# First stage of a fused two-layer transformer kernel: order of GpSimd's and VectorE's preparations and of the first loads

**Profiler page.** The page is one execution under the profiler, slowest core; times in us unless marked ns, Lnnn a source line. Parts: engine busy times, 40 slices in busy tenths (PEclk is TensorE's granted clock), DMA queues, the critical chain, the costliest instruction groups (busy, mean ns, idle before and its releaser), DMA issues.

```text
span 410.0 us, 6762 instructions; the slowest of 8 cores (405.4 to 410.0 us)
## 1 busy us (share of the span) xinstructions
PE 347.0 (85%) x2725; PEld 201.1 (49%) x2725; DVE 251.3 (61%) x439; ACT 165.5 (40%) x227; POOL 78.4 (19%) x150
## 2 busy tenths in 40 slices
PE   0599957999899899989979999998977599999834
PEld 0355534544334343436767776586643344544533
DVE  1755697888898993063316723436369488882563
ACT  1163412566666668871101132213320357668112
POOL 4648160041101024221130200001000000000064
PEclk9999995999999999999989999998896599999968
DMA  6251000010000602008653400000020000000001
GB/s 185 62 148 53 2 2 2 4 31 16 18 2 19 180 10 64 15 1 232 159 200 117 115 0 2 0 2 0 0 53 0 3 3 2 3 4 2 0 2 51
DMA packets 14909, 18.09 MB, mean 44 GB/s; under 512 B 4269, under 2 KB 10221, under 8 KB 14878
## 3 DMA queue, kind: packets, MB, share of 16 engines
q1 hardware_dynamic: 13214, 15.48, 13.5%
q0 software_dynamic: 1664, 2.17, 2.2%
HBM read 15.22 MB, written 0.66 MB: 39 GB/s over the span
## 4 chain that ended last, share of the span: by engine, by line
PE 66%; DVE 13%; ACT 7%; DMA 5%; issue 4%; POOL 3%; SPq 1%; POOLq 0%; DVEq 0%; ACTq 0%
PE psum L1080 11%; DVE tops L1124 8%; PE psum L1486 7%; PE psum L1067 7%; PE psum L1023 7%; PE psum L883 7%; ACT prob L1101 6%; PE psum L1046 5%; PE psum L900 4%; PE psum L927 4%; PE psum L1504 4%; PE psum L1286 3%; DMA x<-in_x 2%; DMA inverses<-den 2%; DMA qT<-topT 1%
## 5 line engine op out<-in xcount | busy, mean ns | idle before, releaser
L1101 ACT ACTIVATE prob<-psum 128x1024 f32<-128x1024 f32 (+3 forms) x128 | 110.3, 892 | 91.9 <-PE psum L1067 90.8
L1124 DVE TENSOR_REDUCE tops<-psum 128x2 f32<-128x1024 f32 (+3 forms) x120 | 132.9, 1149 | 23.5 <-PE psum L1046 23.1
L1080 PE MATMUL psum<-prob,val 128*32 128x512 f32 (+7 forms) x640 | 61.6, 465 | 0.9 <-ACT prob L1101 0.9
L1046 PE MATMUL psum<-kT,qT 64*128 64x512 f32 (+3 forms) x288 | 59.4, 439 | 3.1 <-DVE tops L1124 1.9
L1067 PE MATMUL psum<-qT,kT 64*128 64x512 f32 (+7 forms) x320 | 57.5, 399 | 2.5 <-DVE tops L1124 1.5
L480 POOL TENSOR_SCALAR shifted<-moments 128x1 f32<-128x1 f32 (+2 forms) x23 | 5.5, 238 | 189.6 <-DVE moments L467 189.1
L1023 PE MATMUL psum<-later_keys,eyes 64*128 64x256 bf16 (+2 forms) x288 | 29.4, 286 | 9.8 <-DVE tops L1124 4.9
L1023 PE MATMUL psum<-earlier_queries,eyes 64*128 64x128 bf16 (+2 forms) x384 | 28.1, 226 | 9.8 <-DMA qT<-topT 6.6
L1046 PEld LDWEIGHTS psum<-kT,qT 64*128 64x128 f32 x288 | 28.6, 204 | 15.6 <-ACT prob L1101 6.1
L1386 ACT ACTIVATE prob<-psum 128x256 f32<-128x256 f32 x22 | 8.5, 384 | 64.7 <-PE psum L1486 64.7
L1067 PEld LDWEIGHTS psum<-qT,kT 64*128 64x128 f32 x320 | 28.5, 193 | 12.4 <-DVE tops L1124 7.1
(11 more groups left out here) (115 smaller groups left out, 411.8 us busy)
## 6 DMA issues: line engine op xcount, KB each, us to landing
prob<-in_w_in SPq DMA_DIRECT2D x14, 256.0 KB, 3.2
prob<-in_w_down SPq DMA_DIRECT2D x14, 128.0 KB, 3.8
w_qkv<-in_w_qkv SPq DMA_DIRECT2D x2, 768.0 KB, 8.2
w_qkv<-in_w_in SPq DMA_DIRECT2D x6, 256.0 KB, 4.3
x<-in_x SPq DMA_DIRECT2D x2, 512.0 KB, 6.4
norm<-heads POOLq DMA_DIRECT2D x32, 32.0 KB, 1.8
scratch<-in_w_down SPq DMA_DIRECT2D x8, 128.0 KB, 4.4
normT<-inverses POOLq DMA_DIRECT2D x4, 256.0 KB, 5.1
```

Source lines behind the costliest of these rows:

```text
L1046: last = nc.tensor.matmul(psum[:, slot_bank(s) + half, (a - a0) * keys:(a - a0 + 1) * keys], qT[halves[half], g, qc, a, j * P:(j + 1) * P] ...
L1080: last = nc.tensor.matmul(accs[h * VW:(h + 1) * VW, k % 2, q0 - qc * C:C], val[:, g, kb, h * VW:(h + 1) * VW], prob[:, v % PROBS, h // 2, ...
L1101: nc.scalar.activation(prob[:, v % PROBS, a0:a0 + per, :, 0:q1 - q0].rearrange("p a h q -> p h a q"), psum[:, slot_bank(s):slot_bank(s) + ...
L1124: nc.vector.reduce_max(tops[:, k, 0 if masked else 1, :, a0:a0 + per, j], psum[:, slot_bank(s):slot_bank(s) + 2, 0:per * keys] .rearrange( ...
```

**Starting point.**

| what, before | us |
|---|---|
| median of the runs | 413.47 |
| the profiled execution, its own time | 411.8 |
| its span on the slowest core (core 4) | 410.0 |
| spans of the 8 cores | 405.4 to 410.0 |
| TensorE busy, of the span | 347.0 (85%) |
| TensorE's first transposes start | 13.38 |
| TensorE's first products start | 16.51 |
| TensorE's second half transposes start | 21.83 |
| x, first half: issued, VectorE's statistics start | 0.73, 4.61 |
| x, second half: issued, VectorE's statistics start | 2.25, 11.25 |
| w_qkv issued | 2.72 |
| b_v issued | 3.27 |

**Computes.**

```python
x = x + _layernorm(_L0_attn_ref(_layernorm(x), w_qkv, b_qkv, w_out, b_out))      # causal, 16 heads of 16
x = x + _layernorm(_L0_ffn_ref(_layernorm(x), topk_idx, topk_weight, ...))       # 16 experts, first 256 tokens
x = x + _layernorm(_L1_attn_ref(_layernorm(x), w_qkv, b_qkv, w_proj, b_proj))    # with ALiBi
x = x + _layernorm(_L1_ffn_ref(_layernorm(x), weight, bias))                     # binarised weight
# x: (4, 1024, 256) fp32
def _layernorm(x, axis=-1, eps=1e-05):
    m = jnp.mean(x, axis=axis, keepdims=True)
    v = jnp.var(x, axis=axis, keepdims=True)
    return (x - m) / jnp.sqrt(v + eps)
```

**Patch.** The queue issues w_qkv ahead of x's second half, and the value biases b_v behind both, with the masks. VectorE normalises the first half before it takes the moments of the second. GpSimd fills `val` with ones first, then takes the first root, then builds the selection table, then takes the second root.

```diff
--- before.py
+++ after.py
@@ -546,8 +546,8 @@
         x_own_arrived = sem(n + "x_own_arrived")
         t["x_own_arrived"] = x_own_arrived
     early = [(t["ident"], io["ident"]), (t["b_qk"], io["b_qk"])]
-    weights = [(t["w_qkv"][:, 0], io["w_qkv"][:, 0]), (t["b_v"][:], io["b_v"])]
-    masks = [(t["ident_b"][:], io["ident_b"])]
+    weights = [(t["w_qkv"][:, 0], io["w_qkv"][:, 0])]
+    masks = [(t["b_v"][:], io["b_v"]), (t["ident_b"][:], io["ident_b"])]
     for half in range(2):
         here = slice(ROWS * half, ROWS * half + ROWS)
         masks += [(t["eyes"][here], io["ident_b"].rearrange("(e p) c -> p e c", e=2)),
@@ -586,8 +586,8 @@
                 if u == 0:
                     for dst, src in early:
                         sp.dma_start(dst[:], src).then_inc(early_loaded, 16)
-            for dst, src in weights:
-                sp.dma_start(dst, src).then_inc(weights_loaded, 16)
+                    for dst, src in weights:
+                        sp.dma_start(dst, src).then_inc(weights_loaded, 16)
             for dst, src in masks:
                 sp.dma_start(dst, src).then_inc(masks_loaded, 16)
             sp.wait_ge(transposed, 2)
@@ -632,7 +632,6 @@
             for u in range(2):
                 dve.wait_ge(x_arrived[u], 16)
                 ln.moments(dve, [(s, x[:, s, :]) for s in range(4 * u, 4 * u + 4)])
-            for u in range(2):
                 normalise(dve, u + 1, range(4 * u, 4 * u + 4))
 
         for i in range(2 * HALF * layer, len(order)):
@@ -712,7 +711,7 @@
             dve.wait_ge(v_made, (tiles_before[v] + at) // 2 + 1)
             if layer == 0 and v == 0 and s == 0:
                 dve.wait_ge(ones_set, 1)
-                dve.wait_ge(weights_loaded, 16 * len(weights))
+                dve.wait_ge(masks_loaded, 16 * len(masks))
             dst = val[:, :, CT * token_parts[v].u + s, :].rearrange("p g (j c) -> p g j c", c=VW)[:, :, :, 0:HD]
             shape = dict(g=NG, j=GH)
             nc.vector.tensor_tensor(
@@ -723,12 +722,11 @@
         if layer == 0:
             nc.gpsimd.memset(t["power"][:], -0.5).then_inc(constants_set, 1)
             nc.gpsimd.memset(t["select"][:], 0.0).then_inc(constants_set, 1)
+            nc.gpsimd.memset(val[:], 1.0).then_inc(ones_set, 1)
             pool.wait_ge(constants_set, 2)
+            ln.root(pool, 0, 4, 4)
             make_select(pool)
-            for u in range(2):
-                ln.root(pool, 4 * u, 4, 4 * u + 4)
-
-            nc.gpsimd.memset(val[:], 1.0).then_inc(ones_set, 1)
+            ln.root(pool, 4, 4, 8)
             for step in (prepare_biases, prepare_shares, prepare_binary):
                 step(pool)
         else:
@@ -1031,7 +1029,7 @@
         pe.wait_ge(t[f"second_left{layer}"], len(qk_order(layer)))
         pe.wait_ge(t[f"v_left{layer}"], TB)
         if layer == 0:
-            pe.wait_ge(t["masks_loaded"], 16 * 9)
+            pe.wait_ge(t["masks_loaded"], 16 * 10)
         halves = [slice(ROWS * half, ROWS * half + ROWS) for half in range(2)]
         for s in steps:
             k = s[1]
```

**Forecast.** The core was taken to wait until about 16.5 us, through x's second half. First product 5.2 us earlier, less 0.3 contention (4.9), 0.2 transposes and 0.2 at the end: 413.5 - 4.5 = 409.0 us, range 407.0 to 411.3 us.

**Outcome.** The edit saved 1.0% of the run time.

| | before | after |
|---|---|---|
| median of the runs, us | 413.32 (411.9 to 417.73, 6 runs) | 409.59 (407.93 to 414.75, 6 runs) |
| ratio | | 0.9897, 95% interval 0.9854 to 0.9940 |
| undisturbed cores, mean span, us | 407.63 (226 spans) | 404.17 (46 spans) |
| first product starts, mean of 8 cores, us | 15.76 | 12.26 |
| first mask matmul of the attention stage, mean of 8 cores, us | 51.53 | 48.32 |

What follows compares the result with a forecast made beforehand.

Steps and rivals of the forecast that it cites:

- The waiting VectorE: First stage, until about 16.5 us: VectorE takes both halves' moments before normalising either, though the first product needs only the first.
- The first root on a free GpSimd: GpSimd: ones filled by 5.2 us, free when the first half's moments stand; root of 1.37 us ends near 7.7 us.
- The product could begin at 11.3 us, 5.2 us earlier: TensorE's first product: with the same 3.66 us after normalising starts, it begins at 11.3 us instead of 16.51 us.
- The weights landed about 10.9 us before and are now issued first, so they should just be there: Load of w_qkv: landed about 10.9 us before; issued first, it should just be there for the product at 11.3 us.
- Contention beside the first normalising, 0.3 us allowed: VectorE's first normalising now meets the selection table's short operations on GpSimd; 0.3 us allowed, leaving 4.9 us.
- x's second half near 11.5 us, 0.2 us of waiting: x's second half, behind the weights, lands near 11.5 us, normalised by 17 to 18 us; TensorE's transposes wait at most 0.2 us.
- the 20 us that would have made the kernel slower: Strongest way to slower: weights hold x's second half until about 20 us, second transposes wait for 26 us; 417 us, slower 0.04.
- The shift reaches the end: After the first products TensorE works nearly without a gap; the shift reaches the kernel's end nearly whole, less 0.2 us.

**Why the prediction was right, and what it mis-sized.**

The prediction was 409.0 us; 409.59 us was measured, and the ratio 0.9897 of 413.32 us gives 409.1 us.

**Main cause of the outcome.** The gain comes from VectorE no longer holding back the normalising of x's first half until the second half has landed, once nothing else on the way keeps TensorE waiting. TensorE's first product starts at 12.26 us in place of 15.76 us and attention at 48.32 us in place of 51.53 us. With VectorE's old order alone put back the kernel was slower than before (ratio 1.0063, attention from 53.58 us). But that order alone brought 1.0 of the 3.2 us (0.4 us on the undisturbed cores); GpSimd's and the loads' orders are what lets the rest through. Putting GpSimd's order back left 0.4 us of the gain at attention, putting the loads' back left 1.6 us. The parts do not add up: each removes the wait that the others expose.

**The waiting VectorE: right.** The prediction said that the core waits for a half of x that the first product does not need. With VectorE's order put back alone the first product started at 17.87 us, and on all eight cores the chain of waits ran through x's second half again.

**The first root on a free GpSimd: right.** It was to end near 7.7 us. On core 4 the fill ended at 5.17 us and the root at 7.76 us; the prediction had taken the durations from the rows before.

**"The product could begin at 11.3 us, 5.2 us earlier": mis-sized; this is the term that was too large.** It was worked out on one core, core 4. There it began at 12.13 us, 4.4 us earlier; over eight cores the gain is 3.50 us. Core 4 had been the second latest of the eight before (16.51 us against a mean of 15.76 us, 0.75 us) and had received x's first half early (statistics at 4.61 us against a mean of 5.18 us). Reading the term from one core gave about 1.3 us too much (0.75 and 0.57 us); the wait for the weights cost core 4 itself 0.6 us more.

**"The weights landed about 10.9 us before and are now issued first, so they should just be there": only half right.** After the change they landed at 10.5 us in the mean and were there in time on seven cores, where the product started 0.15 us behind ScalarE's copy. But 10.9 us was most likely not when they had landed before. With w_qkv behind x and b_v off its semaphore, it landed at 13.3 us, and attention started 1.0 us later than after the change. With b_v on the same semaphore as well, the first product waited until 14.06 us. The 10.9 us is best read as the first 16 counts of a semaphore on which two transfers add. The Trainium skill, in "DMA: Bandwidth & Descriptors", section "Why a DMA increments its semaphore by 16 and not by 1", warns that with two such transfers in flight an intermediate count does not tell which has landed; these two runs agree, with 8.2 us shown for w_qkv on the shared semaphore and 10.6 us on its own. In the kernel before the wait was hidden, since the copy that the product also needs ended at 16.4 us on core 4.

**Contention beside the first normalising, 0.3 us allowed: 0.1 us.** Beside the table's short operations it took 1.47 us in place of 1.35 us. The long fill is another matter: moved to the end of GpSimd's list alone, it stretched the second normalising from 1.83 to 5.28 us and started attention at 51.34 us. The prediction knew the 5.10 us beside the fill and assumed a shorter second normalising (14.6 to between 17 and 18 us), but had no term for what this saves; the fill's place is worth 3.0 us at attention by itself (2.0 us on the undisturbed cores, from few spans). The Trainium skill, in "SBUF — State Buffer", section "Who interferes with whom", says that GpSimd and VectorE in its two-port modes, which tensor_scalar can enter, lock each other out for a whole instruction. The trace agrees in kind: one fill of 3.5 us adds 3.5 us to four normalisings (5.28 against 1.83 us), while six casts of 0.3 us add 0.1 us.

**x's second half near 11.5 us, 0.2 us of waiting: too early by 1.3 us.** It came at 12.8 us, 2.3 us later than before, and far from the 20 us that would have made the kernel slower. It cost little, since the products were still running: the gain shrinks from 3.5 us at the first product to 3.2 us at attention, and on cores 0 and 7 the chain runs through this half. On core 0 TensorE's products ended at 17.35 us and the next matmul started at 18.71 us, where 0.2 us had been allowed.

**The shift reaches the end: right.** 3.2 us at attention, 3.5 us on the undisturbed cores (with what two chips may differ in it), 4.3 us (2.5 to 6.0) on the slowest. The predicted 4.5 us lies inside the interval, but the steadier measures say 3.2 to 3.5 us: the time was met more closely than the term deserved, which is luck, and how much of the extra 1 us is the chance of which core is slowest stays open.

**What to carry to other kernels.**

An engine that works in list order can hold the critical path on data that it does not need yet: finish the chain of the first piece before waiting for the second. Then look at what the freed chain meets next, on every engine and every shared semaphore, and move long fills to where the neighbour engine is idle; each of these parts may show next to nothing alone. Read such a term from the mean of all cores, and give a transfer that something waits for a semaphore of its own before trusting its landing time.

**What the runs showed of the hardware.**

- The first products run at half pace: on core 4 after, weight loads of the first eight product rows follow each other by 0.86 us (13.14, 14.00 us), and by 0.44 us in later products of the same shape (21.11, 21.55 us). The granted clock is recorded as 1.00, the level of 2.4 GHz, in all these stretches, so the recorded clock does not explain the difference. TensorE had been idle until its transposes at 8.35 us. The stretch of eight took 5.1 to 6.7 us on different cores and kernels, 5.9 us in the mean both before and after; what ends the slow pace on a core was not tested.
- A small shift in the order of issue moves the landings by much more: with w_qkv moved one place forward (issued 0.47 us earlier) it landed 2.8 us earlier (10.5 against 13.3 us), and x's second half, moved one place back, landed 2.1 to 2.3 us later. The large transfers are in flight side by side: on core 4 after, w_qkv from 2.25 to 12.09 us and x's second half from 2.72 us to just before 13.59 us.
